# Cross-attention and feed-forward layer: one chunk of exponentials added to another by an accumulating transfer

### What is the reference?

```python
def _L0_xattn_ref(query, key, value, mask, Wq, Wk, Wv, Wo):
    Q = (query @ Wq).reshape(b, q_len, G, Hpg, dh) / math.sqrt(dh)
    K = (key @ Wk).reshape(b, kv_len, G, dh)
    V = (value @ Wv).reshape(b, kv_len, G, dh)
    scores = jnp.einsum('bqghd,bkgd->bghqk', Q, K) + m * rel
    scores = jnp.where(mask[:, None, None, None, :], scores, neg)
    w = jax.nn.softmax(scores, axis=-1)
    out = jnp.einsum('bghqk,bkgd->bqghd', w, V)
    return out.reshape(b, q_len, G * Hpg * dh) @ Wo

x = x + _L0_xattn_ref(_layernorm(x), ctx_2048, ctx_2048, mask, Wq, Wk, Wv, Wo)
x = x + _L0_ffn_ref(_layernorm(x), w_gate_up, w_proj)   # ternary weights, silu gate, rms norm
```

### What was edited?

From batch 1 on a transfer issued by GpSimd adds chunk 1 of the exponentials to chunk 0 in place, once the weighted values of chunk 0 have been computed and chunk 1 is there. TensorE then sums two chunks (2, and 0 with 1 in it) instead of three, in another order: chunk 2 opens the accumulation, chunk 0 closes it behind the keys of the next step. The reciprocal is split into two halves of 224 columns, the second one behind the split of the maxima in most steps. The row maxima of round 0 of the batch after next stand ahead of the second `quantize_value`. The values of a later batch go to bank 4 instead of bank 5. GpSimd's multiplication with the inverse stands behind the issue of the transfer.

```diff
+            def add_chunks(b):
+                pool.wait_ge(pvc_done, 3 * b + 1)
+                pool.wait_ge(exp_done, score_pairs(b, 1, 1))
+                pool.dma_start(e_sb[:, 0:G * RS], e_sb[:, G * RS:2 * G * RS], accum_op=ALU.add).then_inc(e_added, 16)
...
             for b in range(1, B - 1):
                 pool.wait_ge(mx_read, row_pairs(b + 1, 1, 0))
                 quantize_rest(2 * b - 1)
-                weigh(b - 1)
-            for t in range(3):
-                invert_deviation(t)
+                if b < B - 2:
+                    add_chunks(b)
+                    pool.wait_ge(mx_done, row_pairs(b + 2, 0, 0))
+                    weigh(b - 1)
+            weigh(B - 3)
+            invert_deviation(0)
+            invert_deviation(1)
+            add_chunks(B - 2)
+            invert_deviation(2)
             weigh(B - 2)
+            add_chunks(B - 1)
...
             def exp(b, c, p, at):
                 act.wait_ge(sc_done, score_pairs(b, c, p))
                 if b and p == 0:
-                    act.wait_ge(pvc_done, 3 * (b - 1) + c + 1)
+                    if c == 0 or b == 1:
+                        act.wait_ge(sums_done, 2 * b + 1)
+                    elif c == 1:
+                        act.wait_ge(e_added, 16 * (b - 1))
+                    else:
+                        act.wait_ge(sums_done, 2 * b)
+                    if c == 1:
+                        act.wait_ge(pvc_done, 3 * b - 1)
...
-                    copy_values(b + 2, 5 if b else 4)
+                    copy_values(b + 2, 4)
...
-            def invert(b):
-                dve.wait_ge(pvc_done, 3 * (b + 1))
+            def invert(b, *parts):
+                dve.wait_ge(sums_done, 2 * b + 3)
                 if b:
                     dve.wait_ge(o_done, b)
-                dve.reciprocal(rec[:, :], bank[DEN][:, 0:RS]).then_inc(rec_done, 1)
+                for k in parts:
+                    cols = slice(k * RS // 2, (k + 1) * RS // 2)
+                    dve.reciprocal(rec[:, cols], bank[DEN][:, cols]).then_inc(rec_done, 1)
...
                 if b:
-                    invert(b - 1)
+                    invert(b - 1, 0)
+                    if b == B - 2:
+                        invert(b - 1, 1)
                 maxima(b + 1, 3, B67, B23)
                 split_max(b + 1)
+                if 0 < b < B - 2:
+                    invert(b - 1, 1)
...
                 quantize_signs(2 * b + 1)
-                quantize_value(2 * b + 1)
                 if b + 2 < B:
                     maxima(b + 2, 0, B01, B23)
+                quantize_value(2 * b + 1)
...
             def weight_sums(b, c):
+                if c == 2 and b:
+                    pe.wait_ge(rec_done, 2 * b)
                 if c == 0 and b:
-                    pe.wait_ge(rec_done, b)
+                    pe.wait_ge(e_added, 16 * b)
                 for g in range(G):
                     to = slice(g * DH, (g + 1) * DH)
                     last = pe.matmul(bank[DEN][to, 0:RS], ones[0:KC, 0:DH], e_v[:, c, g, :],
-                                     start=(c == 0), stop=(c == NC - 1))
-                last.then_inc(pvc_done, 1)
+                                     start=(c == 2), stop=(c == (0 if b else 1)))
+                last.then_inc(sums_done, 1)
...
+                if not more:
+                    weight_sums(b - 1, 0)
...
                 if more:
                     keys(b + 2, 4)
+                    if b:
+                        weight_sums(b - 1, 0)
+                    if b == 1:
+                        weight_sums(0, 1)
...
-                if b:
-                    pe.wait_ge(rec_done, b)
-                else:
+                if b == 0:
                     pe.wait_ge(q_copied, 6)
                     queries(6)
-                    pe.wait_ge(k_copied, 3)
                 if more:
-                    values(b + 2, 5 if b else 4)
+                    pe.wait_ge(k_copied, b + 3)
+                    values(b + 2, 4)
                 else:
+                    pe.wait_ge(rec_done, 2 * b)
                     out_projection(1)
...
                 weighted_values(b, 0)
-                weight_sums(b, 0)
...
                 weighted_values(b, 1)
-                weight_sums(b, 1)
...
             out_projection(3)
+            weight_sums(last - 1, 0)
...
             weighted_values(last, 0)
-            weight_sums(last, 0)
...
             weighted_values(last, 1)
-            weight_sums(last, 1)
...
             weighted_values(last, 2)
             weight_sums(last, 2)
+            weight_sums(last, 0)
```

More of the change, by code:

```diff
@@ L179, in layer @@
             sem(n) for n in ("mx_done", "mx_read", "max_h", "max_split", "mt_done", "max_copied"))
-        sc_done, exp_done, pvc_done, pv_copied, rec_done, o_done = (
-            sem(n) for n in ("sc_done", "exp_done", "pvc_done", "pv_copied", "rec_done", "o_done"))
+        sc_done, exp_done, pvc_done, e_added, sums_done, pv_copied, rec_done, o_done = (
+            sem(n) for n in ("sc_done", "exp_done", "pvc_done", "e_added", "sums_done", "pv_copied", "rec_done", "o_done"))
         abs_done, mean_done, mean_copied, scale_done, mask_done, sign_done, signed, hat_done, rest_done, w_done = (
@@ L279, in weigh @@
                 pool.wait_ge(pv_copied, b + 1)
-                pool.wait_ge(rec_done, b + 1)
+                pool.wait_ge(rec_done, 2 * (b + 1))
                 o = o_t[:, :, b * S:(b + 1) * S]
                 pool.tensor_tensor(o, o, rec[:, :].rearrange("p (r n) -> p r n", r=R), ALU.mult).then_inc(o_done, 1)
+            def add_chunks(b):
+                pool.wait_ge(pvc_done, 3 * b + 1)
+                pool.wait_ge(exp_done, score_pairs(b, 1, 1))
+                pool.dma_start(e_sb[:, 0:G * RS], e_sb[:, G * RS:2 * G * RS], accum_op=ALU.add).then_inc(e_added, 16)
             def quantize_rest(n):
@@ L622, in _ @@
             normalise(0)
-            invert(B - 2)
+            invert(B - 2, 0, 1)
             normalise(1)
@@ L632, in _ @@
             x2_low(2)
-            invert(B - 1)
+            invert(B - 1, 0, 1)
             def hidden(n):
@@ L797, in weighted_values @@
                     to = slice(g * DH, (g + 1) * DH)
-                    pe.matmul(bank[PV][to, 0:RS], v_sb[0:KC, b % 3, c, to], e_v[:, c, g, :],
-                              start=(c == 0), stop=(c == NC - 1))
+                    last = pe.matmul(bank[PV][to, 0:RS], v_sb[0:KC, b % 3, c, to], e_v[:, c, g, :],
+                                     start=(c == 0), stop=(c == NC - 1))
+                last.then_inc(pvc_done, 1)
             def weight_sums(b, c):
+                if c == 2 and b:
+                    pe.wait_ge(rec_done, 2 * b)
                 if c == 0 and b:
-                    pe.wait_ge(rec_done, b)
+                    pe.wait_ge(e_added, 16 * b)
                 for g in range(G):
@@ L948, in step @@
                 if more:
-                    pe.wait_ge(k_copied, b + 3)
                     pe.wait_ge(v_copied, b + 3)
@@ L1060, in _ @@
                     if t == 3:
-                        pe.wait_ge(rec_done, B)
+                        pe.wait_ge(rec_done, 2 * B)
                     elif t == 4:
```

### Where does the old version spend its time?

One profiled execution on the slowest core, in us unless ns is written; L12 is line 12 of the kernel. 1 busy time (PEld: TensorE's weight loads), 2 busy tenths in 40 slices (PEclk: granted clock), 3 DMA queues, 4 the chain that ended last, 5 costly groups with the idle time before them and its releaser, 6 DMA issues.

```text
span 382.7 us, 5843 instructions
## 1 busy us (share of the span) xinstructions
PE 370.9 (97%) x2304; PEld 179.9 (47%) x2304; DVE 270.8 (71%) x458; ACT 163.8 (43%) x240; POOL 59.7 (16%) x55
## 2 busy tenths in 40 slices
PE   8799999999999999999999999999999999999796
PEld 3555546353535444454334455565444444444242
DVE  2624544689797989888977479789978888878310
ACT  1222234364545555462706635367544355334100
POOL 0310200140405050505111100000010000124200
PEclk9899999999999999999999999999999999999999
DMA  8994399420202020000000000000000000001101
GB/s 304 287 205 87 90 205 199 140 82 1 83 2 81 2 83 1 2 2 1 2 1 2 1 2 2 0 2 0 2 1 0 2 0 3 0 27 37 47 27 55
DMA packets 8582, 19.77 MB, mean 52 GB/s; under 512 B 1727, under 2 KB 4159, under 8 KB 8299
## 3 DMA queue, kind: packets, MB, share of 16 engines
q1 hardware_dynamic: 4604, 12.52, 10.2%
q0 software_dynamic: 3152, 6.29, 9.0%
q10 hardware_dynamic: 799, 0.60, 0.7%
HBM read 23.78 MB, written 1.84 MB: 67 GB/s over the span
## 4 chain that ended last, share of the span: by engine, by line
PE 84%; DVE 7%; ACT 3%; POOL 2%; issue 2%; DMA 1%; SPq 0%; POOLq 0%; DVEq 0%
PE pair L1018 24%; PE pair L1048 8%; PE pair L754 7%; PE pair L819 6%; PE pair L767 6%; PE pair L798 6%; PE pair L740 5%; PE pair L747 5%; PE pair L806 5%; PE pair L779 3%; PE pair L813 3%; PE pair L763 3%; DVE row_max L509 2%; ACT e_sb L372 2%; PE pair L775 2%
## 5 line engine op out<-in xcount | busy, mean ns | idle before, releaser
L1018 PE MATMUL pair<-x2t,w_sb 128*128 128x384 f16 (+1 forms) x512 | 99.6, 352 | 0.0
L509 DVE TENSOR_REDUCE row_max<-pair 112x2 f32<-112x750 f32 x64 | 57.7, 934 | 30.6 <-PE pair L767 30.6
L1018 PEld LDWEIGHTS pair<-x2t,w_sb 128*128 128x128 bf16 x512 | 50.0, 98 | 47.8 <-issue 2.0
L372 ACT ACTIVATE e_sb<-pair 125x896 f32<-125x896 f32 x48 | 42.3, 917 | 17.1 <-PE pair L779 16.7
L767 PE MATMUL pair<-k_sb,q_all 32*112 32x375 f32 x256 | 33.0, 473 | 0.0
L448 ACT ACTIVATE ffn_f<-pair 128x384 f32<-128x384 f32 (+1 forms) x32 | 17.2, 538 | 31.4 <-PE pair L1018 31.3
L754 PE MATMUL pair<-xo_t,wqo 128*128 128x448 f32 x64 | 27.4, 576 | 0.8 <-ACT xo_t L346 0.8
L288 POOL TENSOR_TENSOR w_hat<-w_hat,w_sb 128x1024 bf16<-128x1024 bf16 x6 | 12.7, 2121 | 89.6 <-DVE row_max L509 89.6
L531 DVE RECIPROCAL rec<-pair 128x448 f32<-128x448 f32 x8 | 23.6, 2949 | 3.6 <-PE pair L806 3.6
L377 ACT ACTIVATE w2abs<-w_sb 128x1024 bf16<-128x1024 bf16 x24 | 25.3, 1055 | 0.6 <-DVE w_hat L545 0.6
L819 PE MATMUL pair<-wqo,xo_t 128*128 128x512 f32 x56 | 25.5, 598 | 0.0
(11 more groups left out here) (99 smaller groups left out, 500.5 us busy)
## 6 DMA issues: line engine op xcount, KB each, us to landing
ctx_sb<-ctx_t SPq DMA_DIRECT2D x8, 750.0 KB, 4.2
w_sb<-w_gu POOLq DMA_DIRECT2D x4, 1024.0 KB, 11.4
w_sb<-w_proj POOLq DMA_DIRECT2D x1, 2048.0 KB, 23.7
x_sb<-x SPq DMA_DIRECT2D x7, 256.0 KB, 5.8
out<-wqo SPq DMA_DIRECT2D x7, 256.0 KB, 2.0
wqo<-wq SPq DMA_DIRECT2D x1, 1024.0 KB, 7.9
wqo<-wo SPq DMA_DIRECT2D x1, 1024.0 KB, 5.6
q_bias<-max_sb SPq DMA_DIRECT2D x32, 1.8 KB
```

The lines of the kernel that those rows point to most:

```text
L372: act.activation(e_v[:, c, 2 * p:2 * p + 2, :], pair[at][0:KC, :, 0:RS], ACT.Exp).then_inc(exp_done, 1)
L509: dve.tensor_reduce(row_max[:, 2 * p:2 * p + 2, r], pair[at][0:S, :, 0:NKEY], AX_X, ALU.max) \
L1018: last = pe.matmul(bank[to][:, 0:cols], w_gu_v[:, j, c, col:col + P], x2t[:, part, c, at:at + cols], start=(c == 0 and part == 0), stop=(c ...
```

### How fast was the old version?

| | |
|---|---|
| time, median of 3 runs | 383.95 us (383.9 to 384.0) |
| the profiled execution: its time, its span | 384.75 us, 382.7 us |
| busy, share of the span | TensorE 370.9 us (97%), VectorE 270.8 (71%), ScalarE 163.8 (43%), GpSimd 59.7 (16%) |
| chain that ended last, by engine | TensorE 84%, VectorE 7%, ScalarE 3%, GpSimd 2% |
| 132 to 152 us, about one step | TensorE busy 19.71 of 20.00 us, VectorE 17.31, ScalarE 10.46, GpSimd 5.38 |
| granted clock of TensorE, mean | 0.996 |
| length of one step, from the starts of its keys matmuls at 115.61 and 135.29 us | 19.68 us |

### What was expected?

TensorE was taken as the limit in the attention steps, VectorE close behind. About 2.5 us saved in the steps against 1 us at the last batch gave -1.5 us: 382.5 us, range 379.8 to 388.0.

### Faster or slower?

New time over old: 1.0285, so slower.

| | before | changed |
|---|---|---|
| time, median | 383.98 us (383.85 to 384.34, 6 runs) | 395.06 us (393.86 to 396.29, 6 runs) |
| ratio to before | | 1.0285 (95% interval 1.0264 to 1.0306) |
| the profiled execution: its time, its span | 384.75 us, 382.7 us | 393.86 us, 391.8 us |
| TensorE busy | 370.9 us, 97% | 374.4 us, 96% |
| chain that ended last: TensorE, VectorE, transfers | 84%, 7%, 1% | 79%, 7%, 6% |

The kernel became 2.9% slower.

A forecast was written before the change was run, and what follows sets the result against it.

The forecast's parts named there:

- The cost at the last batches: Last batch: about 5 us of TensorE work between the transfer's possible start and need, so it costs about 1 us.
- the later reciprocal of batch 6 hidden by the rest: Last two batches: the delayed reciprocal of batch 6 was to add nothing to the cost of about 1 us.
- The transfers' own waits: Transfer taken as 6 us: fits the 8.5 us of a steady step, costs about 1 us at the last batch.
- The gain in the steps with batches 1 to 5: Attention steps: 0.45 us saved in each of steps 1 to 5; with 0.3 in step 6, about 2.5 us.
- the removed blocks would save time: TensorE, from batch 1 on: seven blocks of 0.75 us removed, at most 5.2 us, not all of it coming through.
- The late start of the reciprocal in the steps: Attention steps: the reciprocal, which began at 117.42, waits for TensorE until after 118.4 and one block more.
- its second half filling VectorE's gap of 1.47 us: Attention steps: the reciprocal's second half moves into the 1.47 us gap before the scale operation; last row maxima start earlier.
- VectorE would become the limit: Attention steps: behind the gap of 1.47 us VectorE has hardly any idle time and becomes the limit.
- The transfer was put at 6 us: Accumulating transfer of 896 KB: 5.0 us at the context load's rate, 10.0 at the weight load's; 6 taken as estimate.
- The way to the other side that was named: Transfer takes 10 us; TensorE waits 1.5 us in six steps, 4 at the last two batches: about 390 us; slower 0.35.

### Why was the prediction wrong?

The prediction was 382.5 us, a little faster; the kernel took 395.06 us, 2.9% slower than 383.98, outside the range of 379.8 to 388.0.

The main cause lies in the last two of eight batches, where the new order and the transfers make TensorE wait. From the copy of the maxima ahead of these two batches to the feed-forward layer the kernel before took 41.97 us and the changed one 49.80, 7.83 more. TensorE waited there 0.87 and 2.48 us for the two transfers and 2.37 us for VectorE, and the output projection behind that last wait took 1.80 us longer at a lower clock: together 7.52 us. With the three blocks of sums put back in their old places for these two batches alone the stage took 42.66 us, and the whole kernel 1.0115 of the time before (1.0061 to 1.0169) instead of 1.0285.

Point by point (a block is the group of matmuls with a matrix of ones that sums one chunk of a batch; a step is one round of the loop over the batches):

- The cost at the last batches was put at about +1 us, with "the later reciprocal of batch 6 hidden by the rest". This step failed worst: +7.83 us. The reciprocal was not hidden. On VectorE it stands ahead of the addition of an earlier projection to x (the attention sum), which frees the PSUM bank of output projection 4, so TensorE waited 2.37 us for that sum, and behind the wait the clock fell (0.68 of full speed on average, a part at 1.2 GHz), so the projection took 5.40 us instead of 3.60. With the transfers of these two batches replaced by blocks of sums and the order kept, wait and slow projection were the same, and 5.69 of the 7.83 us stayed, two blocks of up to 0.89 us among them. With the attention sum put ahead of the reciprocal both were gone, and the stage was 3.29 us shorter.
- The transfers' own waits were seen only for the last batch, as 1 us: 6 us for the transfer, with about 5 us of TensorE's work to hide it. They were 0.87 us for batch 6 and 2.48 us for batch 7. The prediction counted from the end of the weighted values of chunk 0, at 214.77 us for batch 7. But the transfer also needs the exponentials of chunk 1, which were done at 215.65, so it was issued at 216.18 and landed at 222.51, 7.74 us behind that point and not 6.
- The gain in the steps with batches 1 to 5 was put at 0.45 us each, 2.25 in all. They took 2.93 us more: 0.44 in each of the four steps with one moved block (20.12 us against 19.68) and 1.18 in the first, which has two. That the removed blocks would save time was wrong: with one block simply left out of the kernel before, the step took the same 19.68 us, and the kernel 0.9986 of its time (0.9970 to 1.0002). TensorE is busy 97% of the span, but at that place it runs into a wait for VectorE's row maxima, and what it saves ahead of such a wait is lost in it. The block that was put back stands elsewhere, between the keys and the first scores, where nothing absorbs it: without it the steps took 19.23 us, 0.89 less. That this is the predicted 0.45 us under 19.68 is chance, as the prediction counted with the block in the step.
- The late start of the reciprocal in the steps was seen rightly (it waits 2.16 us for TensorE), and so was its second half filling VectorE's gap of 1.47 us ahead of the scale operation. But that VectorE would become the limit was wrong, and the wait cost nothing: with the sums ahead of the keys the reciprocal waited 0.28 us at most, and a step took 20.30 us or more all the same, because the maxima behind it then waited 2.74 to 3.04 us for TensorE.
- The transfer was put at 6 us and took 6.4 (6.3 to 7.0), and in the steps it was there in time, as forecast. The way to the other side that was named, a transfer of 10 us, is not what happened.

TensorE fell to the lower clock behind the wait of 2.37 us. This agrees with the Trainium skill, "TensorE: Matmul & The Clock Gate" (What's actually happening), which says that the default state is throttled and activity releases the throttle. Behind the wait of 2.48 us in the same execution the next matmuls ran at 1.00; why the clock fell at one and not at the other stays open.

Open is also why the time of one kernel varies. The changed kernel's lies within 2.4 us; the kernel before stayed within 0.5 in the six runs beside it, but went from 383.72 to 386.09 in the thirteen beside the experiments. Three runs of the changed kernel, of 393.86 to 394.92 us, show a mean granted clock of 0.996, and its three of 395.21 to 396.29 one of 0.991. The profile that is read here is of the fastest, so 2.0 of the 11.1 us between the medians are not in these accounts. With the attention sum moved, the clock also fell behind the wait for the last transfer; that this happens in the slower runs of the changed kernel would fit, but was not tried.

### What carries over to other kernels?

A high busy share does not make an instruction worth its duration: look at what ends the next wait behind it on its engine. Work ahead of a wait for another engine can be free to keep and worthless to remove (a block of 0.75 us left out of each step gave nothing here), and the same work moved in front of the instructions that the other engine waits for can cost its full size (0.89 us here). Where a loop's last rounds have less other work in them, trace each moved operation through every engine's program order there, down to the buffers it holds back, before a latency that fits the steady rounds is taken to fit the last ones.

### What did the runs show of the hardware?

- The accumulating transfer of 896 KB within SBUF took 6.33 to 6.41 us from issue to landing in the last two batches and up to 7.0 in the steps, against a median of 4.3 for the context load of 750 KB. In the four steps with one moved block the row maxima on VectorE and the exponentials on ScalarE were no slower beside it (933 and 917 ns each on average, against 933 and 918 in the same steps before).
- Waits of nearly the same length did not do the same to the clock: behind 2.37 us it fell to 0.68 on average over the next 5.3 us, behind 2.48 us in the same execution the next matmuls ran at 1.00 (5.36 us for the first 32 of the feed-forward layer), and behind 2.49 us, in the kernel with the attention sum moved, it was 0.58.
- A reciprocal of 224 columns took 1.55 us and one of 448 columns 2.95, so two halves cost 0.15 us more than the whole.
